# Local attention layers of a transformer block on one Trainium2 core: projections, rotation and attention merged into one loop over tiles

## The chip, the cores and the metric

The kernel runs on one core of one Trainium2 chip, in one launch. The metric is the device time of the launch in microseconds (us), as a median over runs. The engines are named as in the profile: PE (TensorE, matmuls), PEld (its weight loads), DVE (VectorE), ACT (ScalarE), POOL (GpSimd) and SP (the queue that starts the transfers). All arithmetic of the part that is changed is in 32-bit floats.

## The reference

Four sequences of 512 tokens with 128 features pass through cross attention with 16 heads (stage A), two layers of local attention with a gated feed-forward part (stage B), an autocorrelation attention (stage C), and causal attention with eight dense experts (stage D). The change touches the attention part of the two layers of stage B:

```python
def _layer(x, wqkv, qs, ksc, wo, ...):
    h = shift_token(x)
    q, k, v = jnp.split(h @ wqkv, 3, axis=-1)      # 8 heads of 64
    q = l2norm(q) * qs
    k = l2norm(k) * ksc
    q, k = rotary_xpos(q, k)
    o = local_attention(q, k, v)    # windows of 64; a query sees its own window and the one before
    x = x + o @ wo
...
bq = q.reshape(b, h, w, WINDOW, d) * QK_SCALE      # QK_SCALE = 8
sim = jnp.where(mask, -jnp.finfo(sim.dtype).max, sim)
attn = jax.nn.softmax(sim, axis=-1)
```

## The kernel before, in words

Two rounds of a loop take two sequences each; a sequence is a "stream" (0 or 1) with its own buffers and four PSUM banks. Each engine has its own instruction order, written by hand: for each stream a generator yields at named phases, and `alternate` takes one phase of stream 0, then the same phase of stream 1, and so on. An engine executes in exactly this order, and semaphores hold it where data or a buffer is not ready. A `Ring` is a list of PSUM banks that are used in turn: `take` on PE, `filled` for the reader, `emptied` for the next writer. In stage B of the kernel before, ring S has two banks (q and k products, later scores), T one (transposes) and M one (v products, later attention outputs).

Attention of a layer is done for 4 tiles of 128 tokens and 2 streams, in two loops one after the other. A run of both loops for both streams is called a pass here; there are four (2 rounds x 2 layers).

- The projection loop (phases "B qk"): PE multiplies a tile with the weights of q, k and v (L406, 128x512 each). ACT squares q and k (L819) and copies v into two layouts, `vmix` and `vnat` (L836 to L839). DVE sums the squares by head (L1116), multiplies with the rotary tables (L1124, L1128), adds the two rotated halves of q (L1109; those of k are added by POOL, L1434) and multiplies with the reciprocal norm (L1112), which POOL takes with a power (L1432). PE transposes the result (L397), and ACT copies it to `qT` and `kTz` (L824, L829, L830).
- The attention loop (phases "B s"): its unit is four heads of one tile. PE makes the scores (L525), DVE adds the mask and takes the maximum of each head in one instruction a head (L1153) and negates them (L1158), ACT takes the exponentials (L848), PE transposes them (L397), ACT copies them out (L784), PE multiplies with v (L543), DVE divides by the sums (L1141, L1142) into `o8`, PE transposes (L397), ACT copies to `oT` (L853).

Scores of a head have 64 rows of contraction. In the kernel before they are made with all 128 rows: `kTz` holds each head in a copy of its own, with zeros in the other 64 rows, which POOL clears ahead of layer 0 in each round (L1424, 4608 elements a partition). Behind the loops PE multiplies with `wo` (L416).

## Time and profile before

| | |
|---|---|
| time, median of 3 runs | 1487.76 us (1484.99 to 1490.38) |
| profiled execution, own time | 1484.99 us |
| its span in the trace | 1483.4 us |
| mean granted TensorE clock | 0.898 of full speed |
| busy: PE, DVE, ACT, POOL | 81%, 53%, 42%, 23% of the span |

The span is from the first to the last instruction; 1.6 us of the time lie around it. Busy shares are means over stages with different limits, so the prediction reads the four passes by themselves. Times are us from the start of the span; in the timeline a row gives start, duration, engine, line, operation, what it writes and reads, the count, and in brackets how long the engine was idle before it and who ended that. Rows of DVE and ACT overlap by up to 0.1 us, so the prediction counts from start to start.

### The profile page before, as it was taken

How to read it: one execution, taken by the hardware profiler on the slowest of the kernel's cores; microseconds unless marked ns; L12 is line 12 of the kernel's file. 1: busy time of each engine (PE TensorE's matmuls, PEld its weight loads, DVE VectorE, ACT ScalarE, POOL GpSimd, SP SyncE). 2: the span in 40 equal slices, each digit the busy share in tenths (PEclk: the TensorE clock that was granted, in tenths of full speed). 3: DMA queues.
4: the chain of work that ended last, by engine and by line, in shares of the span. 5: the costliest groups of instructions: out<-in, count | busy, mean ns of one | idle time of the engine just before them, and what ended most of it. 6: DMA issues, size and time to landing. Idle time of an engine off the chain costs nothing. (4 is left out here: it accounts for less than half of the span.)

```text
span 1483.4 us, 22934 instructions
## 1 busy us (share of the span) xinstructions
PE 1202.9 (81%) x8440; PEld 753.3 (51%) x8440; DVE 779.8 (53%) x2699; ACT 623.7 (42%) x1504; POOL 342.2 (23%) x376
## 2 busy tenths in 40 slices
PE   5866788678787889799958677886878868897998
PEld 3543575367434433566735435743665434335666
DVE  6777743963544851411267777448644448424112
ACT  3635653674201027333236366546742110373332
POOL 4028401820402014100040283028113020140000
PEclk9998899889788879899969988998898878798999
DMA  4000001000001000000040000010000010000000
GB/s 175 2 1 0 1 2 46 12 1 2 17 0 57 1 1 2 0 29 29 1 165 2 1 0 2 2 57 1 2 1 17 1 57 1 1 2 0 29 30 15
DMA packets 11346, 28.34 MB, mean 19 GB/s; under 512 B 3296, under 2 KB 7392, under 8 KB 10464
## 3 DMA queue, kind: packets, MB, share of 16 engines
q1 hardware_dynamic: 11232, 26.84, 5.2%
q8 instruction: 70, 1.15, 0.3%
q14 instruction: 44, 0.36, 0.1%
HBM read 25.78 MB, written 1.05 MB: 18 GB/s over the span
## 5 line engine op out<-in xcount | busy, mean ns | idle before, releaser
L406 PE MATMUL ps<-normal,place 128*128 128x512 f32 x384 | 192.8, 641 | 0.0
L416 PEld LDWEIGHTS ps<-place,region 128*128 128x128 f32 x1472 | 169.7, 192 | 15.7 <-issue 14.3
L416 PE MATMUL ps<-place,region 128*128 128x128 f32 x1472 | 170.6, 275 | 0.0
L397 PE MATMUL ps<-cs,probs 128*128 128x128 f32 (+1 forms) x640 | 106.3, 291 | 49.4 <-DVE probs L1112 29.9
L957 ACT ACTIVATE region<-ps,place 128x512 f32<-128x512 f32 x128 | 87.9, 687 | 127.8 <-PE ps L406 125.1
L1385 POOL TENSOR_SCALAR small<-mv 128x4 f32<-128x4 f32 x32 | 7.3, 229 | 560.4 <-DVE mv L995 560.4
L1343 DVE SCALAR_TENSOR_TENSOR y<-ps,gates,y 128x128 f32<-128x128 f32 x128 | 36.0, 344 | 183.1 <-PE ps L416 183.1
L397 PEld LDWEIGHTS ps<-cs,probs 128*128 128x128 f32 (+1 forms) x640 | 75.4, 149 | 102.5 <-DVE probs L1112 42.8
L406 PE MATMUL ps<-place,hT 128*128 128x512 f32 x224 | 123.3, 680 | 1.0 <-ACT hT L778 0.6
L406 PEld LDWEIGHTS ps<-normal,place 128*128 128x128 f32 x384 | 72.0, 206 | 92.6 <-issue 49.2
L798 ACT ACTIVATE probs<-probs,nm 128x77 f32<-128x77 f32 x256 | 88.4, 347 | 59.5 <-DVE nm L1087 59.2
L397 PE MATMUL ps<-cs,normal 128*128 128x128 f32 x240 | 48.9, 339 | 73.3 <-DVE normal L1000 22.1
L1279 DVE TENSOR_REDUCE region<-ps 128x2 f32<-128x768 f32 (+3 forms) x88 | 91.9, 1118 | 11.7 <-PE ps L671 11.7
L1153 DVE CUSTOM_DVE_ANT_0 probs<-ps,cs 128x128 f32<-128x128 f32 x256 | 59.1, 287 | 69.3 <-PE ps L525 69.2
L848 ACT ACTIVATE probs<-probs,nm 128x128 f32<-128x128 f32 x256 | 80.7, 390 | 34.8 <-DVE nm L1158 34.7
L1432 POOL TENSOR_TENSOR rn<-rn,mhalf 128x16 f32<-128x16 f32 x32 | 93.7, 2929 | 2.7
L935 ACT ACTIVATE probs<-ps 128x1024 f32<-128x1024 f32 (+3 forms) x44 | 28.4, 706 | 141.2 <-PE ps L694 141.2
L694 PE MATMUL ps<-region 32*128 32x128 f32 (+3 forms) x512 | 74.7, 521 | 2.8 <-DVE region L1281 2.8
L397 PEld LDWEIGHTS ps<-cs,normal 128*128 128x128 f32 x240 | 31.9, 169 | 88.5 <-DVE normal L1000 44.3
L525 PE MATMUL ps<-region 128*64 128x128 f32 x1024 | 73.3, 294 | 0.0
L1291 DVE COPY region<-ps 64x512 f32<-64x512 f32 x32 | 22.0, 689 | 97.5 <-PE ps L707 97.0
L525 PEld LDWEIGHTS ps<-region 128*64 128x64 f32 x1024 | 60.8, 147 | 9.4 <-issue 9.4
(214 smaller groups left out, 2136.3 us busy)
## 6 DMA issues: line engine op xcount, KB each, us to landing
place<-experts_in SPq DMA_DIRECT2D x16, 512.0 KB, 4.0
place<-weights SPq DMA_DIRECT2D x4, 1668.0 KB, 10.9
place<-constants SPq DMA_DIRECT2D x2, 2048.0 KB, 7.4
wt<-weights SPq DMA_DIRECT2D x2, 640.0 KB, 6.1
place<-weights SPq DMA_DIRECT2D x2, 600.0 KB, 3.9
x<-x_in SPq DMA_DIRECT2D x4, 256.0 KB, 3.6
cs<-constants SPq DMA_DIRECT2D x2, 512.0 KB, 4.9
x_result<-x SPq DMA_DIRECT2D x4, 256.0 KB, 2.5
```

The lines of the kernel that those rows point to most:

```text
L397: last = nc.tensor.transpose(bank[0:cols, i * at:i * at + rows], source(i), ident[0:rows, 0:rows])
L406: last = nc.tensor.matmul(bank[0:rows, 0:cols], lhsT, rhs, start=(i == 0), stop=(i == len(terms) - 1))
L416: last = nc.tensor.matmul(bank[:, t * cols:(t + 1) * cols], lhsT, rhs, start=(i == 0), stop=(i == len(pairs) - 1))
L525: last = nc.tensor.matmul(bank[win * WIN:(win + 1) * WIN, n * P:(n + 1) * P], st.qT[:, h // 2, q0:q0 + WIN], st.kTz[:, h, q0:q0 + P], star ...
L694: last = nc.tensor.matmul(banks[:, b, k * P:SEQ], st.kD[rows(s), g, k * P:(k + 1) * P], st.qD[rows(s), g // 2, k * P:SEQ], start=True, sto ...
L798: last = nc.scalar.activation(row, row, ACT.Exp, bias=st.nm[:, i % 2, n:n + 1], accum_out=st.sums_of[:, t % 2, 4 * g + n:4 * g + n + 1])
L848: last = nc.scalar.activation(row, row, ACT.Exp, bias=st.nm[:, i % 2, n:n + 1], scale=QK_SCALE)
L957: nc.scalar.activation(st.hid[:, e % 2, n, :], S.bank(key), ACT.Gelu, bias=fc1b[:, e, n:n + 1]).then_inc(S.empty(key), 1)
L1153: last = v.tensor_tensor_reduce(probs[:, k, n * P:(n + 1) * P], S.bank(key)[:, n * P:(n + 1) * P], mask, 1.0, SENTINEL, ALU.add, ALU.max, ...
L1279: v.tensor_reduce(out, src, X_AXIS, ALU.max, negate=True).then_inc(st.K.empty(key), 1)
L1343: last = v.scalar_tensor_tensor(out=y[:, t], in0=src[:, t * P:(t + 1) * P], scalar=st.gates[:, t, e:e + 1], in1=y[:, t], op0=ALU.mult, op1 ...
L1432: g.tensor_tensor(st.rn[:, i % 2, :], st.rn[:, i % 2, :], mhalf[:], ALU.pow).then_inc(st.norms.sem, 1)
```

## The change

The two loops become one, with seven steps of four phases. In step i, "B s" makes the scores of tile i-2 (both halves), transposes q and k of tile i-1, and transposes the attention output of tile i-3; "B qkv" makes the products of tile i; "B p" transposes the exponentials of tile i-2; "B o" makes its attention outputs. A unit is now the even or the odd heads of a tile. The parts:

- Two rings of two banks each replace S, T and M inside the loop: Q (k, q, and their transposes) and R (scores, `oT`, v, exponentials, outputs). `settle` waits for the last use of every bank where the sets of rings change.
- Scores use 64 rows: `qT[half]` and `kT[half]`, where even heads lie in partitions 0 to 63 and odd heads in 64 to 127; matmuls of the two halves alternate and write different banks. `kTz` becomes `kT`, half as large, copied by one ACT instruction a tile in place of two, and POOL clears 256 elements a partition in place of 4608.
- Squares, one of the two rotation buffers and `o8` get buffers of their own, since `probs`, `probsT` and `normal` are now in use by the attention at the same time.
- k is multiplied and rotated ahead of q. The sum of the two halves of q (L1109 before) is done right behind the rotation, not at the head of the next step. The factor 8 of the scores moves into the rotary table.

The diff, cut to its core:

```diff
-        kz, qz, vz = LHEADS * (WIN + SEQ), PAIRS * SEQ, TILES * VW
-        self.kTz = part(0, LHEADS, WIN + SEQ)
+        kz, qz, vz = PAIRS * (WIN + SEQ), PAIRS * SEQ, TILES * VW
+        self.kT = part(0, PAIRS, WIN + SEQ)
...
-        self.sq = self.probsT[:]
-        self.t1 = [self.probs[:], turned_qk[:]]
+        at = kz + qz + 2 * vz
+        self.sq = part(at, 2, 512)
+        self.t1 = [part(at + 1024, 2, 512), turned_qk[:]]
...
+        self.Q = Ring(sem, "queries_keys" + s, one[0:2])
+        self.R = Ring(sem, "local" + s, one[2:4])
...
-                            for i in range(TILES + 1):
+                            settle(S, T, M)
+                            for i in range(TILES + 3):
+                                r, u, o = i - 1, i - 2, i - 3
+                                if 0 <= u < TILES:
+                                    banks = []
+                                    for e in range(2):
+                                        reuse(st.R)
+                                        banks.append(st.R.take(("B s", l, u, e)))
+                                    pe.wait_ge(*st.Q.emptied(("B tk", l, u)))
+                                    for n in range(PAIRS):
+                                        for win in range(2):
+                                            q0 = u * P + win * WIN
+                                            for e in range(2):
+                                                half = slice(64 * e, 64 * e + 64)
+                                                last = nc.tensor.matmul(
+                                                    banks[e][win * WIN:(win + 1) * WIN, n * P:(n + 1) * P],
+                                                    st.qT[half, n, q0:q0 + WIN], st.kT[half, n, q0:q0 + P], start=True, stop=True)
+                                                if n == PAIRS - 1 and win == 1:
+                                                    last.then_inc(st.R.fill(("B s", l, u, e)), 1)
+                                if 0 <= r < TILES:
+                                    pe.wait_ge(*st.rotated.done((l, r)))
+                                    for j, name in enumerate(("B tq", "B tk")):
+                                        turn(st, (name, l, r), lambda n: st.t1[r % 2][:, j, n * P:(n + 1) * P], ring=st.Q)
+                                if 0 <= o < TILES:
+                                    pe.wait_ge(*st.R.emptied(("B o", l, o, 1)))
+                                    turn(st, ("B oT", l, o), lambda n: st.o8[:, n * P:(n + 1) * P], ring=st.R)
+                                yield ("B s", l, i)
...
+                                if i < TILES:
+                                    product(st, ("B k", l, i), [(tile(hT, i), wqkv[:, 512:1024])], ring=st.Q)
+                                    product(st, ("B q", l, i), [(tile(hT, i), wqkv[:, 0:512])], ring=st.Q)
+                                    product(st, ("B v", l, i), [(tile(hT, i), wqkv[:, 1024:1536])], ring=st.R)
+                                yield ("B qkv", l, i)
...
+                            for i in range(TILES + 3):
+                                r, u, o = i - 1, i - 2, i - 3
+                                if 0 <= r < TILES:
+                                    act.wait_ge(*st.cleared.done("B"))
+                                    for name, dst, at in (("B tq", st.qT, 0), ("B tk", st.kT, WIN)):
+                                        key = (name, l, r)
+                                        act.wait_ge(*st.Q.filled(key))
+                                        nc.scalar.activation(dst[:, :, at + r * P:at + (r + 1) * P],
+                                                             st.Q.bank(key).rearrange("p (n k) -> p n k", n=PAIRS), ACT.Copy
+                                                             ).then_inc(st.Q.empty(key), 1)
+                                if 0 <= u < TILES:
+                                    for e in range(2):
+                                        act.wait_ge(*st.maxima.done(("B", l, 2 * u + e)))
+                                        for n in range(4):
+                                            row = st.probs[:, e, n * P:(n + 1) * P]
+                                            last = nc.scalar.activation(row, row, ACT.Exp, bias=st.nm[:, e, n:n + 1])
+                                        last.then_inc(st.exps.sem, 1)
+                                if 0 <= o < TILES:
+                                    key = ("B oT", l, o)
+                                    act.wait_ge(*st.R.filled(key))
+                                    nc.scalar.activation(st.oT[:, :, o * P:(o + 1) * P], st.R.bank(key).rearrange("p (n k) -> p n k", n=PAIRS),
+                                                         ACT.Copy).then_inc(st.R.empty(key), 1)
+                                yield ("B s", l, i)
...
+                                if 0 <= u < TILES:
+                                    for e in range(2):
+                                        key = ("B s", l, u, e)
+                                        if u:
+                                            dve.wait_ge(*st.R.filled(("B p", l, u - 1, e)))
+                                        mask = c("local")[:, (0 if u == 0 else P):(P if u == 0 else 2 * P)]
+                                        scores = made(key, st.R)
+                                        for n in range(4):
+                                            last = v.tensor_tensor_reduce(
+                                                probs[:, e, n * P:(n + 1) * P], scores[:, n * P:(n + 1) * P], mask,
+                                                1.0, SENTINEL, ALU.add, ALU.max, mx[:, e, n:n + 1])
+                                        last.then_inc(st.R.empty(key), 1)
+                                        dve.wait_ge(*st.R.emptied(key))
+                                        v.tensor_scalar(nm[:, e, :], mx[:, e, :], -1.0, None, ALU.mult).then_inc(st.maxima.sem, 1)
+                                yield ("B s", l, i)
...
+                                        last.then_inc(st.Q.empty((name, l, i)), 1)
+                                    dve.wait_ge(*st.Q.emptied(("B q", l, i)))
+                                    v.tensor_tensor(st.t1[i % 2][:, 0], st.t1[i % 2][:, 0], st.t2[:, 0], ALU.add
+                                                    ).then_inc(st.queries_added.sem, 1)
+                                yield ("B qkv", l, i)
+                                yield ("B p", l, i)
+                                if 0 <= u < TILES:
+                                    if u:
+                                        dve.wait_ge(*st.R.filled(("B oT", l, u - 1)))
+                                    for e in range(2):
+                                        key = ("B o", l, u, e)
+                                        src = made(key, st.R)[:, 0:4 * VN].rearrange("p (h d) -> p h d", h=4)
+                                        link(v.reciprocal(st.rden[:, e, 0:4], src[:, :, LHD]))
+                                        v.tensor_tensor(st.o8.rearrange("p (h a d) -> p a h d", a=2, h=4)[:, e],
+                                                        src[:, :, 0:LHD], st.rden[:, e, 0:4, None].broadcast_to([P, 4, LHD]),
+                                                        ALU.mult).then_inc(st.R.empty(key), 1)
+                                yield ("B o", l, i)
...
                         pool.wait_ge(*st.ones.done("B"))
-                        g.memset(st.kTz[:], 0.0).then_inc(st.cleared.sem, 1)
+                        g.memset(st.kT[:, :, 0:WIN], 0.0).then_inc(st.cleared.sem, 1)
```

Where the order changes, PE first. In the kernel before, this is PE in the middle of the attention loop, two units (one of each stream) and the start of the next: `probs` are exponentials being transposed, `region` in L525 is `qT` and `kTz`, `normal` is `o8`.

```order
L397 MATMUL ps<-cs,probs 128x128 x4
L525 MATMUL ps<-region 64x128 x8
L397 MATMUL ps<-cs,normal 128x128 x4
L543 MATMUL ps<-region,probsT 64x96 x8
L397 MATMUL ps<-cs,probs 128x128 x4
L525 MATMUL ps<-region 64x128 x8
```

In the changed kernel this is PE in step i=3, both streams (L530 scores, L415 transposes, of q and k from `region`, of `o8` from `QT`, of exponentials from `probs`; L424 the products, L561 the attention outputs):

```order
L530 MATMUL ps<-region 64x128 x16
L415 MATMUL ps<-cs,region 128x128 x8
L415 MATMUL ps<-cs,QT 128x128 x4
L530 MATMUL ps<-region 64x128 x16
L415 MATMUL ps<-cs,region 128x128 x8
L415 MATMUL ps<-cs,QT 128x128 x4
L424 MATMUL ps<-place,hT 128x512 x6
L415 MATMUL ps<-cs,probs 128x128 x16
L561 MATMUL ps<-region,probsT 64x96 x32
```

The products of the next tile now stand between a tile's scores and the transposes of its exponentials, for both streams, and the products of both streams stand behind the transposes of stream 1, which wait for its rotation.

On ACT the kernel before does, for one tile and stream of the projection loop, this (squares, `qT`, two pieces of `kTz`, v):

```order
L819 ACTIVATE probsT<-ps 128x512 x2
L824 ACTIVATE region<-ps 128x4x128
L829 ACTIVATE region<-ps 64x4x128
L830 ACTIVATE region<-ps 64x4x128
L836 ACTIVATE region<-ps 64x8x64
```

In the changed kernel ACT does this in a full step (copies of q and k L837, exponentials L845, `oT` L850, squares L859, v L863 to L866, exponentials' transposes L872):

```order
L837 ACTIVATE region_0<-ps_0 128x4x128 x2
L845 ACTIVATE probs_0<-probs_0,nm_0 128x128 x8
L850 ACTIVATE region_0<-ps_0 128x4x128
L837 ACTIVATE region_1<-ps_1 128x4x128 x2
L845 ACTIVATE probs_1<-probs_1,nm_1 128x128 x8
L850 ACTIVATE region_1<-ps_1 128x4x128
L859 ACTIVATE region_0<-ps_0 128x512 x2
L863 ACTIVATE region_0<-ps_0 64x8x64
L866 ACTIVATE region_0<-ps_0 128x8x64
L859 ACTIVATE region_1<-ps_1 128x512 x2
L863 ACTIVATE region_1<-ps_1 64x8x64
L866 ACTIVATE region_1<-ps_1 128x8x64
```

The squares of both streams now stand behind the copies, exponentials and `oT` copies of both streams.

## Rows read from the trace of the kernel before

**Rows 1.** Stretches of the first round's layer-1 pass, and the sum over all four passes

```profile
core 0: us, PE busy (x) PEld busy (x) DVE busy (x) ACT busy (x) POOL busy (x), PEclk, DMA share, GB/s
...
255.80:310.90 55.10, 37.02 (x114) 18.17 (x114) 45.20 (x72) 35.20 (x62) 40.89 (x24) 0.85 0.08 34
310.90:359.70 48.80, 43.99 (x609) 36.69 (x608) 26.15 (x176) 34.35 (x90) 0.00 (x0) 0.96 0.01 2
...
sum 418.80, PE 325.72 PEld 218.92 DVE 285.70 ACT 275.18 POOL 171.45; mean PE 40.72 PEld 27.36 DVE 35.71 ACT 34.40 POOL 21.43
```

**Rows 2.** Timeline, DVE in the projection loop

```profile
266.48 1.23 DVE L1112 TENSOR_TENSOR probs<-probs,rn 128x1024 f32<-128x1024 f32 x1
...
267.62 1.21 DVE L1116 TENSOR_REDUCE ss<-probsT 128x16 f32<-128x1024 f32 x1
...
271.27 0.68 DVE L1109 TENSOR_TENSOR probs<-probs,normal 128x512 f32<-128x512 f32 x1
...
271.98 1.23 DVE L1112 TENSOR_TENSOR probs<-probs,rn 128x1024 f32<-128x1024 f32 x1
```

**Rows 3.** Timeline, DVE in the attention loop, one unit of each kind

```profile
187.06 0.29 DVE L1153 CUSTOM_DVE_ANT_0 probs<-ps,cs 128x128 f32<-128x128 f32 x1 [0.59 <-PE ps L525]
...
188.03 0.17 DVE L1158 TENSOR_SCALAR nm<-mx 128x4 f32<-128x4 f32 x1
...
188.11 0.18 DVE L1141 RECIPROCAL rden<-ps 128x4 f32<-128x4 f32 x1
...
188.32 0.42 DVE L1142 TENSOR_TENSOR normal<-ps,rden 128x256 f32<-128x256 f32 x1
```

**Rows 4.** Timeline, ACT in the projection loop (v, squares) and the attention loop

```profile
132.99 0.60 ACT L839 ACTIVATE region<-ps 128x512 f32<-128x512 f32 x1
...
133.48 1.08 ACT L819 ACTIVATE probsT<-ps 128x512 f32<-128x512 f32 x2
...
196.79 1.28 ACT L848 ACTIVATE probs<-probs,nm 128x128 f32<-128x128 f32 x4 [1.72 <-DVE nm L1158]
...
197.97 0.57 ACT L853 ACTIVATE region<-ps 128x512 f32<-128x512 f32 x1
...
198.45 0.58 ACT L784 ACTIVATE probsT<-ps 128x512 f32<-128x512 f32 x1
```

**Rows 5.** Timeline, PE in the attention loop, unit by unit

```profile
181.27 1.09 PE L525 MATMUL ps<-region 128*64 128x128 f32 x16
182.19 0.83 PE L543 MATMUL ps<-region,probsT 128*64 128x96 f32 x16
182.95 0.66 PE L397 MATMUL ps<-cs,probs 128*128 128x128 f32 x4
183.54 1.09 PE L525 MATMUL ps<-region 128*64 128x128 f32 x16
```

**Rows 6.** Timeline, first tile of the layer-1 pass, by engine

```profile
255.81 7.57 PE L406 MATMUL ps<-place,hT 128*128 128x512 f32 x16 [0.32 <-ACT hT L778]
...
258.46 1.22 DVE L1116 TENSOR_REDUCE ss<-probsT 128x16 f32<-128x1024 f32 x1 [3.70 <-ACT probsT L819]
...
260.11 2.93 POOL L1432 TENSOR_TENSOR rn<-rn,mhalf 128x16 f32<-128x16 f32 x1
...
263.01 1.27 POOL L1434 TENSOR_TENSOR probs<-probs,normal 128x512 f32<-128x512 f32 x1
...
267.76 1.11 PE L397 MATMUL ps<-cs,probs 128*128 128x128 f32 x4 [4.38 <-DVE probs L1112]
```

**Rows 7.** Timeline, ahead of the layer-0 pass of the first round

```profile
106.22 1.11 DVE L1000 TENSOR_SCALAR y<-x,mv,rstd 128x128 f32<-128x128 f32 x4 [0.88 <-POOL rstd L1386]
...
108.42 4.00 POOL L1424 MEMSET region<- 128x4608 f32 x1 [0.90 <-DVE region L1101]
108.46 4.35 DVE L1000 TENSOR_SCALAR y<-x,mv,rstd 128x128 f32<-128x128 f32 x3
...
112.92 1.08 PE L397 MATMUL ps<-cs,y 128*128 128x128 f32 x4 [4.39 <-issue]
```

**Rows 8.** The page's groups: scores of stage D, 32 rows each, on PE

```profile
L694 PE MATMUL ps<-region 32*128 32x128 f32 (+3 forms) x512 | 74.7, 521 | 2.8 <-DVE region L1281 2.8
```

**Rows 9.** Timeline, first exponentials of layer 1

```profile
312.18 1.28 ACT L848 ACT_TABLE_LOAD   x1
...
314.06 1.28 ACT L848 ACTIVATE probs<-probs,nm 128x128 f32<-128x128 f32 x4 [0.59 <-DVE nm L1158]
```

More of the change, by code:

```diff
@@ L82, in __init__, with settled @@
         self.at = {}
+    def settled(self):
+        took = [0] * len(self.banks)
+        for s, n in self.at.values():
+            took[s] = n + 1
+        return [(self.free[s], n) for s, n in enumerate(took) if n]
     def reused(self):
@@ L813, in stream_program @@
                                 if i < TILES:
-                                    for j, name in enumerate(("B q", "B k")):
+                                    if i:
+                                        act.wait_ge(*st.sums.done((l, i - 1)))
+                                    for j, name in ((1, "B k"), (0, "B q")):
                                         key = (name, l, i)
-                                        act.wait_ge(*S.filled(key))
-                                        if i and j == 0:
-                                            act.wait_ge(*st.sums.done((l, i - 1)))
-                                        nc.scalar.activation(st.sq[:, j, :], S.bank(key), ACT.Square).then_inc(st.squares.sem, 1)
@@ L1160, in stream_program @@
+                                yield ("B o", l, i)
                             yield ("B wo", l)
@@ L1427, in stream_program @@
                             yield ("B shift", l)
-                            for i in range(TILES + 1):
+                            for i in range(TILES + 3):
+                                yield ("B s", l, i)
                                 if i < TILES:
```

190 lines of the change are left out of this document (58 added, 132 removed).

## The prediction

> **What bounds the kernel now.** I read the table of stretches first, because busy shares over 1483 us mix four stages. A pass of the local attention takes 55.1 us for its projection loop and 48.8 us for its attention loop, 103.9 us in layer 1 of the first round, and 418.8 us for all four passes [rows 1]. The reader is to see in the two stretches which engine fills each: DVE is busy 45.2 of 55.1 us in the first, PE 44.0 of 48.8 us in the second, where DVE works only 26.2 and POOL nothing [rows 1]. Two loops with different limits, one behind the other: DVE over both has 71.4 us of work, ACT 69.6, PE 81.0. So a merged loop has room down to some 75 to 80 us, if nobody waits; whether it gets there is decided by the order of work on each engine.
>
> Then I read the timelines for the step from the start of one operation to the start of the next. DVE, a tile and stream: 1.14 us for the multiplication with the norm, 3.65 for the sum of squares and both rotations, 0.71 for the addition of q [rows 2]. A unit of the maxima takes 1.1 us from the first to the end of the negation, and a unit of the division 0.6 [rows 3]. ACT: four exponentials 1.18, a copy 0.5 to 0.6, two squares 1.08 [rows 4]. PE: scores of a unit 0.92, outputs 0.76, four transposes 0.6 with 0.66 to the end of the last [rows 5]. POOL: 3.2 us for the norm and 1.27 for the addition of k [rows 6].
>
> **The sum, step by step.** I count each step i of the new loop from the moment DVE starts on it.
>
> DVE has, per stream, 1.14 + 2 x 1.1 = 3.34 us in phase "B s", 3.65 + 0.71 = 4.36 in "B qkv", 2 x 0.6 = 1.2 in "B o"; both streams 17.8 us. It can't start "B qkv" until ACT has squared k and q of stream 0, and on ACT these squares now stand behind "B s" of both streams. That is the chain that sets a step. DVE's multiplication ends at 1.23, PE's transposes of q are there 0.7 later, at 1.95; then ACT needs per stream two copies (1.15), two units of exponentials (2.36), the `oT` copy (0.5), so 4.0, twice 8.0; and two squares, 1.1. The squares are ready at 11.1. DVE has been done with "B s" since 6.7 and idles 4.4 us; behind its wait stand the rotations of both streams, the divisions and the next step's multiplications, for which PE waits. From there 2 x 4.36 + 2 x 1.2 = 11.1 of DVE work: **a full step (i=3) takes 22.2 us**. PE's outputs of stream 0 are there by 18.7 (ACT ends the v copies of both streams at 15.8, copies two transposes in 1.0, PE makes outputs in 1.5 behind its own last transposes), before DVE asks at 19.8, and POOL ends its addition for stream 1 at 16.7 + 3.4 + 1.3 = 21.4; both are hidden, with 1 us to spare each.
>
> - i=2 has no `oT`: 22.2 - 2 x 0.5 = 21.1 us (rounded).
> - i=4 has no "B qkv". ACT ends the `oT` copies at 10.0, copies the transposes of the four units in 2.0, PE makes outputs up to 13.4, DVE divides the last: 14.1 us.
> - i=5 and i=6, to the first matmul with `wo`: scores 0.6, DVE's and ACT's chain through both streams' exponentials and `oT` copies 7.2, four copies 2.0, outputs 1.2, division 0.7, last transpose 0.6: 12.3 us.
> - i=0 and i=1, from the first product: DVE starts after 2.65, as it did [rows 6], works 2 x 4.36 on tile 0; the multiplication for stream 1 waits for POOL, which takes two tiles one behind the other: 1.2 + 2 x (3.3 + 1.3) = 10.4 after DVE's start, and is held some 0.5 more by DVE's own multiplication. All transposes must pass before the next products on PE (it is in order), so the squares of tile 1 are ready 17.2 us after DVE's start, and 2 x 4.36 of DVE work end i=1: 2.65 + 17.2 + 8.7 = 28.6 us.
>
> Together 98.3 us. In the old loop PE's transposes after a wait of 4.38 us took 1.11 us for 0.66 [rows 5, 6], since the clock had fallen to its lower level; in i=2 and i=3 the same stands on the chain, for which I add 1.2: **99.5 us a pass**. Layer 1 also needs ACT's table load of 1.28 us. It was hidden, since the exponentials waited until 314.06 anyway [rows 9]; in the new order ACT is the chain at this point, so it costs 1.3 in two passes. The four passes of before sum to 3.2 us more than 4 x 103.9 [rows 1]; layer 0 starts colder, and I leave it that. 4 x 99.5 + 2.6 + 3.2 = 403.8 us for 418.8: **-15.0 us**.
>
> The clearing by POOL is the second term. While it clears 4608 elements, DVE's normalization of stream 1 needs 4.35 us for three tiles, where four took 1.11, and PE waits 4.39 us for it [rows 7]. With 256 elements the clearing takes about 0.2, so DVE needs 0.85: -3.5 us in each round, **-7.0 us**. The Trainium skill ("SBUF — State Buffer", section "Who interferes with whom") says that DVE and GpSimd hold their shared port pair exclusively, and the loser waits for the whole instruction; by this trace that agrees (a 4.35 us DVE row beside a 4.00 us POOL row). By that rule the whole of DVE's loss goes with the clearing.
>
> The scores with 64 rows: 0.92 us a unit now; the nearest row for strips of rows that overlap is stage D's, 512 matmuls of 0.521 us each in 74.7 us, 0.146 apart, some 3.6 in flight [rows 8]. So a tile's scores lie between 2 x 0.92 = 1.84 (no gain) and half of it. In i=2 to 4 PE makes them while DVE multiplies, hidden either way; in i=5 they are exposed, worth up to 0.9 us a pass. I took the middle. The Trainium skill ("TensorEngine Tiling (Array Packing)", "Theoretical Speedup") gives up to 2x for a contraction of 64; by it the sum would be 0.4 us a pass lower. The single copy of `kT` in place of two pieces saves 0.6 us of ACT a tile and stream, which is in the chain above. Moving 8 into the table, the new buffers and k ahead of q cost nothing: the same instructions over the same sizes. `settle` waits on banks that the wait ahead of it already covers.
>
> Sum: -22.0 us on the profiled execution's 1485.0, so 1463.0. The runs shown have their median 2.8 us higher, at 1487.8; I forecast 1465 for the median.
>
> **Rivals.**
> 1. *The likeliest*: as above, a step of about 22 us on the chain DVE, PE, ACT, DVE. My handover times may be off by 0.3 us at each of some four handovers in each of the six steps that count, 4 us a pass: 1449 to 1481. Chance 0.66.
> 2. *The overlap is better.* If the squares did not wait (ACT's copies and exponentials run faster back to back than I count, or DVE's order leaves room), i=2 and i=3 fall to DVE's own 17.8 us and i=4 towards 11: 11 us less a pass, 1465 - 44 = 1421. Against it: ACT's order is fixed, its 9.1 us are rows, not waits. Half of it (1443) is possible. Chance 0.13.
> 3. *TensorE's clock falls in the merged loop*, and the change is slower. Now the projection loop has a mean granted clock of 0.85 and the attention loop 0.96 [rows 1]; the merged loop has PE waits of 2 to 3 us in every step, and in the old loop a wait of 4.38 us brought the lower of the two levels (1.2 GHz) [rows 6]. If it stays there, all of PE's rows double: scores of a tile 3.7 us, four transposes 1.1 to 1.3, and the six products 11 (eight take 7.57 us [rows 6]): the squares are ready some 3.4 later, at 14.5, outputs come only at 26, and a full step takes 29 us in place of 22; with the other steps 25 us a pass, 1565 in all. The point from which it decides is 5.6 us a pass, a quarter of this. For it: idle places; against: PE is busy about 17 of 22 us. Chance 0.15, of which 0.08 slower than before and 0.07 around it (1483 to 1492).
> 4. *The change doesn't do what it says*: POOL's clearing does not hold DVE up, or what it frees is lost to a DVE wait right behind. Then the 7.0 us stay: 1472. The bracket of PE's wait in [rows 7] speaks against it. Chance 0.06, and it lies inside rival 1's range.
>
> **How the numbers follow.** Faster by over 0.3% (under 1483.3; about what a measurement of this kernel can tell from no change): 0.64 + 0.13 + 0.06 = 0.83; within 0.3%: 0.02 + 0.07 = 0.09; slower 0.08. The range that leaves out 0.2 reaches from just beyond the half of rival 2 to the price of rival 3 at which all the gain is gone: 1440 to 1487. Between the bounds of the scores alone lie 4 us, and the likeliest case's own range is 1449 to 1481.
>
> **What the profile after would show.** Right: passes of 98 to 101 us; in a full step DVE idle about 4 us ahead of the sum of squares, released by ACT's squares, and no other DVE wait over 1 us; starts of L1150 for stream 0 22 us apart; the three-tile normalization ahead of layer 0 at 0.85 us; a tile's scores (L530) under 1.84 us. Wrong: DVE waiting for PE's scores or outputs (rival 3, with a granted clock under 0.85 in the pass), steps near 18 us (rival 2), or DVE's multiplication waiting for POOL in every step, which I hold to be hidden by 1 us only: 1 us more there would cost as much as one of my handovers.

## The result, and the profile after

The changed kernel takes 1478.73 us, median of 6 runs (1474.80 to 1480.84), the kernel before 1489.30 (1484.99 to 1490.38) beside it. The ratio is 0.9929, with a 95% interval of 0.9909 to 0.9948: 10.6 us faster. The forecast was 1465, a gain of 22 to 24 us. The direction holds and the time lies in the range, but less than half of the gain came.

The profiled execution spans 1476.2 us (1483.4 before), its mean granted clock is 0.893 (0.898 before). I look first at the four passes, from the first product to the first matmul with `wo`, in the table of stretches, as in [rows 1]:

```profile
core 0: us, PE busy (x) PEld busy (x) DVE busy (x) ACT busy (x) POOL busy (x), PEclk, DMA share, GB/s
112.56:215.92 103.36, 72.04 (x721) 51.17 (x721) 70.03 (x248) 60.40 (x142) 36.88 (x24) 0.87 0.01 1
253.40:355.38 101.98, 71.40 (x720) 52.15 (x721) 70.19 (x248) 61.47 (x143) 36.88 (x24) 0.87 0.04 15
850.69:952.92 102.23, 73.67 (x720) 52.38 (x721) 70.08 (x248) 60.69 (x142) 36.88 (x24) 0.85 0.00 1
990.54:1093.05 102.51, 72.85 (x721) 51.90 (x721) 69.93 (x248) 61.68 (x143) 36.88 (x24) 0.85 0.04 15
sum 410.08, PE 289.96 PEld 207.60 DVE 280.23 ACT 244.25 POOL 147.53; mean PE 72.49 PEld 51.90 DVE 70.06 ACT 61.06 POOL 36.88
```

The passes give back 8.7 us of 418.8, where 15.0 were forecast. No engine is near full in any of them: the two loops of [rows 1], each near the limit of one engine, have become one loop in which every engine waits.

The second term is the clearing ahead of the layer-0 pass. The timeline that answers to [rows 7], all engines, and what follows up to the first product:

```profile
108.61 0.38 POOL L1446 MEMSET region<- 128x256 f32 x1 [0.90 <-DVE region L1120]
108.65 0.86 DVE L1019 TENSOR_SCALAR y<-x,mv,rstd 128x128 f32<-128x128 f32 x3
...
109.61 1.09 PE L415 MATMUL ps<-cs,y 128*128 128x128 f32 x4 [1.36 <-issue]
...
110.80 0.59 ACT L795 ACTIVATE hT<-ps 64x512 f32<-64x512 f32 x1 [1.02 <-PE ps L415]
...
111.40 0.59 ACT L796 ACTIVATE hT<-ps 64x511 f32<-64x511 f32 x1
...
112.56 5.88 PE L424 MATMUL ps<-place,hT 128*128 128x512 f32 x9 [1.86 <-ACT hT L796]
```

DVE's three tiles take 0.86 us for 4.35, as forecast, and stream 1's transposes start at 109.61 for 112.92. But the first product starts at 112.56 for 113.79: of 3.3 us only 1.2 reach it. Before, it stood 0.87 us behind the start of the transposes (112.92 to 113.79), now 2.95, after a wait of 1.86 us for ACT's copy of *stream 1's* transposes. The product itself is stream 0's. The same place in layer 1, PE before, and then PE after:

```profile
254.86 0.63 PE L397 MATMUL ps<-cs,y 128*128 128x128 f32 x4 [0.39 <-issue]
```

```profile
250.76 0.63 PE L415 MATMUL ps<-cs,y 128*128 128x128 f32 x4 [0.40 <-issue]
253.40 5.39 PE L424 MATMUL ps<-place,hT 128*128 128x512 f32 x12 [2.01 <-ACT hT L796]
...
266.05 1.97 PE L415 MATMUL ps<-cs,region 128*128 128x128 f32 x8 [7.27 <-DVE region L1131]
...
282.61 1.97 PE L415 MATMUL ps<-cs,turned_qk 128*128 128x128 f32 x8 [6.23 <-DVE turned_qk L1131]
284.50 1.99 PE L530 MATMUL ps<-region 64*64 64x128 f32 x32
...
325.56 1.10 PE L530 MATMUL ps<-region 64*64 64x128 f32 x32 [3.08 <-DVE QT L1178]
...
337.63 4.52 PE L561 MATMUL ps<-region,probsT 128*64 128x96 f32 x64
...
351.04 2.87 PE L561 MATMUL ps<-region,probsT 128*64 128x96 f32 x64
```

Before, the first product followed 0.95 us behind (254.86 to 255.81, [rows 6]), now 2.64. The four entries cost 2 x 1.69 + 2 x 2.08 = 7.5 us. With the passes (-8.7) and the clearing (-6.6) that makes -7.8, where the two spans differ by 7.2. It closes with some luck: the stretch between the two rounds is 2.9 us longer than this account has it, and the one behind the last pass 3.1 us shorter, both with work that the change leaves alone.

The outputs of the last two tiles are 64 records each, 4.52 us once and 2.87 once. The stretches by step (i=2, i=3, then i=4 to the `wo` matmul, layer 1) show where:

```profile
326.47:355.38 28.91, 22.05 (x304) 18.72 (x297) 15.64 (x91) 18.10 (x50) 0.00 (x0) 0.88 0.01 2
...
281.33:304.83 23.50, 18.57 (x164) 14.12 (x168) 17.50 (x64) 15.67 (x35) 11.16 (x8) 0.74 0.01 1
304.83:326.47 21.64, 15.57 (x196) 11.11 (x188) 17.22 (x64) 13.94 (x34) 8.81 (x6) 1.00 0.00 1
```

The one step at full clock takes 21.64 us, and it had been forecast at 22.2. Step i=2 lacks the `oT` copy of this step, but has the table load and a clock of 0.74: 23.50.

What bounds a step is the forecast's chain. DVE in the steps 2 and 3 of layer 1; the multiplications at 281.33 and 304.83 open these steps:

```profile
281.33 1.22 DVE L1131 TENSOR_TENSOR turned_qk<-turned_qk,rn 128x1024 f32<-128x1024 f32 x1
...
293.25 1.22 DVE L1150 TENSOR_REDUCE ss<-region 128x16 f32<-128x1024 f32 x1 [4.54 <-ACT region L859]
...
304.83 1.22 DVE L1131 TENSOR_TENSOR region<-region,rn 128x1024 f32<-128x1024 f32 x1
...
315.52 1.22 DVE L1150 TENSOR_REDUCE ss<-region 128x16 f32<-128x1024 f32 x1 [4.07 <-ACT region L859]
```

DVE waits 4.54 and 4.07 us for the squares (4.4 were forecast). And ACT in between, whose rows stand without a gap from 285.22 to the squares at 292.16, is busy with both streams' exponentials, copies and, new at this place, the table load of [rows 9]:

```profile
285.22 1.28 ACT L845 ACT_TABLE_LOAD   x1
286.52 2.45 ACT L845 ACTIVATE probs<-probs,nm 128x128 f32<-128x128 f32 x8
288.87 1.05 ACT L837 ACTIVATE region<-ps 128x512 f32<-128x512 f32 x2
289.82 2.44 ACT L845 ACTIVATE probs<-probs,nm 128x128 f32<-128x128 f32 x8
292.16 1.06 ACT L859 ACTIVATE region<-ps 128x512 f32<-128x512 f32 x2
```

So there are two theories of the missing 14 us. **A, entry and clock:** the chain is as forecast; 7.5 us are the wait at each entry, and the 6.3 by which the passes exceed the forecast (410.1 for 403.8) are there because TensorE's clock is lower in the merged loop than I counted. **B, the chain itself:** steps are longer because a handover or an engine was mis-sized, DVE or the scores. The experiments also take the clearing alone and price the chain.

### The profile page after: what moved, and what is told of

It reads as the page before. It is cut to its first block and busy times, and to the rows that moved or that the text cites. A ratio compares the mean times of both kernels' runs of the same rounds, so it can differ in the third digit from the quotient of the medians.

```text
span 1476.2 us, 22858 instructions
## 1 busy us (share of the span) xinstructions
PE 1164.0 (79%) x8440; PEld 742.3 (50%) x8440; DVE 767.8 (52%) x2699; ACT 597.3 (40%) x1472; POOL 311.7 (21%) x376
## 5 line engine op out<-in xcount | busy, mean ns | idle before, releaser
L424 PE MATMUL ps<-normal,place 128*128 128x512 f32 x384 | 194.1, 645 | 0.0
L424 PEld LDWEIGHTS ps<-normal,place 128*128 128x128 f32 x384 | 72.4, 207 | 93.4 <-issue 50.2
L424 PE MATMUL ps<-place,hT 128*128 128x512 f32 x224 | 108.2, 636 | 7.7 <-ACT hT L796 7.7
L415 PE MATMUL ps<-cs,probs 128*77 128x128 f32 (+1 forms) x512 | 77.0, 280 | 38.9 <-ACT region L866 16.1
L415 PEld LDWEIGHTS ps<-cs,probs 128*77 128x77 f32 (+1 forms) x512 | 60.0, 146 | 65.7 <-issue 35.4
L845 ACT ACTIVATE probs<-probs,nm 128x128 f32<-128x128 f32 x256 | 78.2, 393 | 19.3 <-DVE nm L1146 19.2
L837 ACT ACTIVATE region<-ps 128x512 f32<-128x512 f32 x64 | 36.4, 594 | 117.3 <-PE ps L415 117.0
L1150 DVE TENSOR_REDUCE ss<-region 128x16 f32<-128x1024 f32 x32 | 38.9, 1216 | 76.0 <-ACT region L859 76.0
L424 PEld LDWEIGHTS ps<-place,hT 128*128 128x128 f32 x224 | 44.9, 208 | 59.3 <-issue 58.9
L415 PE MATMUL ps<-cs,normal 128*128 128x128 f32 x112 | 28.1, 399 | 59.1 <-DVE normal L1019 22.4
## 6 DMA issues: line engine op xcount, KB each, us to landing
place<-weights SPq DMA_DIRECT2D x4, 1668.0 KB, 11.7
```

Of the source, the lines that this page charges most:

```text
L415: last = nc.tensor.transpose(bank[0:cols, i * at:i * at + rows], source(i), ident[0:rows, 0:rows])
L424: last = nc.tensor.matmul(bank[0:rows, 0:cols], lhsT, rhs, start=(i == 0), stop=(i == len(terms) - 1))
L837: nc.scalar.activation(dst[:, :, at + r * P:at + (r + 1) * P], st.Q.bank(key).rearrange("p (n k) -> p n k", n=PAIRS), ACT.Copy).then_inc(s ...
L845: last = nc.scalar.activation(row, row, ACT.Exp, bias=st.nm[:, e, n:n + 1])
L1150: v.tensor_reduce(st.ss[:, i % 2, :], st.sq.rearrange("p a (h d) -> p (a h) d", d=LHD), X_AXIS, ALU.add).then_inc(st.sums.sem, 1)
```

## The experiments

Each kernel was timed beside the kernel before, and each ratio is to that one. A difference of a few us between two of the changed kernels is safer from their ratios than from their medians.

### Entry: no empty phase in step 0

In step 0 phase "B s" is empty on all four engines, but the tour still visits both streams in it, so PE passes stream 1's wait for ACT's copies of its transposes (with `settle` behind it) ahead of stream 0's products.

```diff
-                                yield ("B s", l, i)
+                                if i:
+                                    yield ("B s", l, i)
```

> The changed kernel, but step 0 has no phase "B s" of its own: after the shift, stream 0 goes straight on to its products. Theory 1 (the loop's new first phase makes PE pass stream 1's wait for its shifted input before stream 0's products): the first product of a pass starts 1.7 us earlier in layer 1 (2.64 us behind stream 1's transposes now, 0.95 in the kernel before) and about as much in layer 0; four passes, 6 to 8 us less than the changed kernel's 1478.7, so about 1471 to 1473. Rival (what starts earlier waits for something else: the reciprocal norms on POOL, or the squares): the first product is earlier, but the second step is not, and the time stays at 1477 to 1480.

Measured: 1467.01 us, ratio 0.9847 (0.9817 to 0.9876), 11.7 us below the changed kernel. PE:

```profile
109.89 1.08 PE L415 MATMUL ps<-cs,y 128*128 128x128 f32 x4 [1.35 <-issue]
110.77 7.78 PE L424 MATMUL ps<-place,hT 128*128 128x512 f32 x12
```

The product follows 0.88 us behind the start of the transposes, as before the change (0.87); in layer 1 it is 1.26 us, where it was 0.95 before and 2.64 in the changed kernel. The gain is larger than these 7 us of waits. Part of the rest is that the end of a pass came to a better clock: in layer 1 its last steps, the same instructions, take 27.1 us for 28.9:

```profile
321.20:348.29 27.09, 20.30 (x316) 16.84 (x308) 15.54 (x91) 18.10 (x50) 0.00 (x0) 0.95 0.01 2
```

The clock is 0.95 for 0.88, and both tiles' outputs take 2.9 us where one took 4.52. The edit touches nothing in those steps. It isn't so in every pass: in layer 0 of the second round they take 28.9 us at a clock of 0.88.

### The clearing, put back and taken away alone

First, the changed kernel, whose POOL clears as much as before (4352 elements for 256), all the rest left:

```diff
+        self.kTq = part(0, kz + qz)
-                        g.memset(st.kT[:, :, 0:WIN], 0.0).then_inc(st.cleared.sem, 1)
+                        g.memset(st.kTq, 0.0).then_inc(st.cleared.sem, 1)
```

> The changed kernel, but POOL clears 4352 elements a partition ahead of layer 0 (kT and qT) in place of 256, as many as before but for 6%. Theory (the clearing stops DVE's normalization of stream 1): the three-tile row grows from 0.86 us to about 4.1, the pass starts 3.1 to 3.4 us later in both rounds, +6 to +7 us: about 1485. Rival (what the smaller clearing freed was lost again at the shift): +2 to +3 us only, about 1481.

Measured: 1484.56 us, ratio 0.9969 (0.9949 to 0.9990), 5.8 us above the changed kernel. Its timeline:

```profile
108.32 3.79 POOL L1447 MEMSET region<- 128x4352 f32 x1 [0.90 <-DVE region L1121]
108.36 4.14 DVE L1020 TENSOR_SCALAR y<-x,mv,rstd 128x128 f32<-128x128 f32 x3
...
112.61 1.09 PE L416 MATMUL ps<-cs,y 128*128 128x128 f32 x4 [4.18 <-issue]
```

DVE's loss is back, 4.14 us beside a memset of 3.79. Then the other way round: the kernel before, whose POOL waits for stream 1's normalization before it clears.

```diff
+                        pool.wait_ge(*streams[1].normed.done("B"))
```

> The kernel before, with one edit: POOL clears kTz only after DVE has normalized stream 1, so that the clearing no longer stops it; both clearings then end by about 118 us, where POOL's first norm starts at 119. Theory: the clearing's part of the change is had without the merged loop, 3.3 us in each round, 1481 to 1483 for 1488.4, and what the merging of the loops itself gives is the small rest of the change, 3 to 4 us. Rival (the clearing is worth 2 us or less once POOL's first norm waits for it, and the merged loop gave the rest): 1485 to 1488.

Measured: 1482.97 us, ratio 0.9956 (0.9940 to 0.9972), 0.44% or 6.6 us faster than the kernel before. DVE, POOL and PE:

```profile
108.55 0.86 DVE L1000 TENSOR_SCALAR y<-x,mv,rstd 128x128 f32<-128x128 f32 x3
...
109.53 7.82 POOL L1425 MEMSET region<- 128x4608 f32 x2 [1.92 <-DVE y L1000]
...
110.39 4.47 PE L406 MATMUL ps<-place,hT 128*128 128x512 f32 x5
```

The first product starts at 110.39 for 113.79. Of the change's 10.6 us the clearing therefore makes some 6 to 7; the merged loop gives 0.9929 / 0.9956 = 0.9973, 4 us, where it was to give 15. By the two intervals that 4 may be anything from 0 to 8.

### The clock, kept up by work that nothing needs

PE repeats stream 1's product for v 7 times in step 0 and 6 times in step 1, and makes the outputs of step 3 twice. It writes the same values into the bank that the real product or output then takes, so results stay what they were.

```diff
+                                    for again in range(st.index * (7, 6, 0, 0)[i]):
+                                        if again == 0:
+                                            reuse(st.R)
+                                        nc.tensor.matmul(st.R.banks[len(st.R.at) % 2], tile(hT, i), wqkv[:, 1024:1536], start=True, stop=True)
...
-                                        for n in range(4):
+                                        for n in [n for a in range(1 + (i == 3)) for n in range(4)]:
```

> The changed kernel with work added on PE alone where it idles: stream 1's v product is done 8 times over in step 0 and 7 times in step 1 (6 and 5 us more of PE work ahead of the transposes of the next step), and the outputs of step 3 twice (2.8 us). The results are the same. Theory 2 (PE's idle time ahead of the transposes lets the clock fall to its lower level, and the transposes, scores and outputs behind it are on the path): eight transposes in steps 1, 2 and 4 take 1.1 us in place of 1.97, the scores 1.1 in place of 1.98, and the pass is 2 to 4 us shorter; 8 to 16 us less, 1463 to 1471. Rival (clock is no cost there, PE has slack): no change or, since the added work delays the real one, 0 to 4 us more, 1478 to 1483.

Measured: 1464.47 us, ratio 0.9852 (0.9820 to 0.9884), 14.3 us less than the changed kernel by the medians and 11.5 by the ratios, with *more* work on PE. The mean clock is 0.919 for 0.893, and the layer-1 pass takes 99.2 us at 0.97:

```profile
249.07:348.26 99.19, 79.06 (x810) 54.02 (x811) 69.76 (x248) 61.13 (x143) 36.87 (x24) 0.97 0.04 15
```

PE's transposes in the steps 1 and 2:

```profile
261.72 1.09 PE L415 MATMUL ps<-cs,region 128*128 128x128 f32 x8 [1.25 <-DVE region L1135]
...
277.68 1.09 PE L415 MATMUL ps<-cs,turned_qk 128*128 128x128 f32 x8 [1.08 <-DVE turned_qk L1135]
278.70 1.10 PE L530 MATMUL ps<-region 64*64 64x128 f32 x32
```

Eight transposes take 1.09 us for 1.97, scores 1.10 for 1.99. PE waits 1.1 to 1.3 us ahead of them, where it waited 6.2 to 7.3. The Trainium skill ("TensorE: Matmul & The Clock Gate", section "Why this matters for your kernels") advises against idle gaps of PE between bursts of matmuls because of the lower clock; this trace agrees, with 1.97 us behind the gap and 1.09 without it.

This trace also tests the forecast's sum with the clock taken out. The layer-0 pass of the first round, by step (i=0 and 1, i=2, i=3, then i=4 to the `wo` matmul), for which 28.6, 21.1, 22.2 and 26.4 were forecast:

```profile
113.87:143.00 29.13, 26.96 (x98) 12.70 (x98) 19.81 (x35) 12.53 (x23) 16.90 (x11) 0.92 0.00 0
143.00:163.71 20.71, 14.40 (x180) 10.09 (x172) 17.24 (x63) 15.20 (x36) 11.16 (x8) 1.00 0.01 2
163.71:185.35 21.64, 17.98 (x252) 13.58 (x244) 17.21 (x63) 13.95 (x34) 8.81 (x6) 1.00 0.01 2
185.35:211.85 26.50, 18.75 (x305) 15.62 (x297) 15.51 (x91) 18.00 (x50) 0.00 (x0) 1.00 0.01 2
```

No stretch is off by more than 0.6 us. The four passes add to 394.2 us, and the forecast without its two terms for the clock (1.2 a pass, and 3.2 for layer 0) has 395.8. In the changed kernel they add to 410.1: the clock costs at least 15.8 us there, 4 a pass, where the forecast held 4.8 + 3.2 = 8.0. That leaves little for theory B.

### Scores twice

```diff
-                                    for n in range(PAIRS):
-                                        for win in range(2):
+                                    for again, n, win in [(a, n, w) for a in range(2) for n in range(PAIRS) for w in range(2)]:
```

> The changed kernel, but PE makes the scores of each tile twice over (the same matmuls again, same banks), so that they take about 1.96 us a tile, a little more than at the old width (1.84). Theory (the 64-row scores are hidden behind DVE's multiplication in steps 2 to 4 and exposed only in step 5): 0.9 us more in step 5 and up to 0.9 where stream 1's scores are already late, 1 to 2 us a pass, +4 to +8 us: 1483 to 1487. Rival A (scores cost nothing anywhere): 1479. Rival B (the halved scores are what the change gains by: every tile's scores are on the path, eight tiles a pass): +7 us a pass, about 1506.

Measured: 1481.75 us, 3.0 above the changed kernel by the medians, ratio 0.9977 (0.9952 to 1.0002), 7 by the ratios. A tile's scores are then 64 records in 1.98 us. The loss fits the exposed place at the end of a pass (0.9 us more, once or twice in each of four passes: 3.5 to 7 us). Step 3 takes 21.64 us in the first pass, as in the changed kernel, so the scores are hidden there, and theory B finds no support in them. The added scores also raise the clock at the end of the passes (0.95 for 0.88), so that the price is what is left after that gain.

### The table load earlier

In layer 1, ACT takes one exponential of one element at the end of step 0, when it waits anyway.

```diff
+                                    if i == 0 and l == 1:
+                                        nc.scalar.activation(st.small[:, 7:8], mhalf[:, 0:1], ACT.Exp)
```

> The changed kernel, but in layer 1 ACT takes one exponential of one element at the end of its work on tile 0, so that the table load (1.28 us) falls into ACT's wait of step 0. Theory (in the merged loop the load stands on the chain of step 2 of layer 1): 1.3 us a pass in two passes, -2 to -3 us: about 1476. Rival (hidden as before): 1478 to 1479. The difference is near what five rounds can tell, so the row of step 2 in the trace decides: DVE's wait for stream 0's squares 4.54 us now, 3.3 by the theory.

Measured: 1472.65 us, ratio 0.9899 (0.9872 to 0.9926), 6.1 us less by the medians and 4.5 by the ratios. ACT and then DVE:

```profile
259.27 1.28 ACT L868 ACT_TABLE_LOAD   x1
```

```profile
293.13 1.22 DVE L1152 TENSOR_REDUCE ss<-region 128x16 f32<-128x1024 f32 x1 [3.11 <-ACT region L859]
```

DVE's wait in step 2 falls by 1.43 us (4.54 to 3.11), twice in the kernel: 2.9 us. The load was on the chain, as forecast. What the kernel gains beyond that, 1.6 to 3 us, this trace can't place: it is of the fastest execution, 1465.41 us, of a kernel whose slowest took 1476.83. In it the outputs at the end of the layer-1 pass take 2.87 us in both tiles, for 4.52 and 2.87.

### The squares ahead of the other stream

This prices the chain. The products of k and q and their squares move from phase "B qkv" to the end of the same stream's "B s", so that ACT squares stream 0's tile before it turns to stream 1's exponentials. PE, and the same on ACT:

```diff
-                                yield ("B s", l, i)
                                 if i < TILES:
                                     product(st, ("B k", l, i), [(tile(hT, i), wqkv[:, 512:1024])], ring=st.Q)
                                     product(st, ("B q", l, i), [(tile(hT, i), wqkv[:, 0:512])], ring=st.Q)
+                                yield ("B s", l, i)
+                                if i < TILES:
                                     product(st, ("B v", l, i), [(tile(hT, i), wqkv[:, 1024:1536])], ring=st.R)
```

> The changed kernel, but the products of k and q and ACT's squares of them stand at the end of phase "B s" of their own stream, ahead of stream 1's copies and exponentials. Theory (DVE's wait for the squares, 3.6 to 4.5 us in each of steps 1 to 3, is ACT's order, not ACT's load): squares of stream 0 are ready about 7.1 us into a step in place of 11; DVE instead waits some 1.5 us for stream 1's scores, since PE makes two products ahead of them; a full step falls from 21.6 to 19.5 or 20 us, step 1 by about 1.5 us, and the entry of the pass by 1.7 us as in the run without the phase: 6 to 7.5 us a pass, 24 to 30 us in all, 1449 to 1455. Rival (ACT is full: squares moved ahead push the exponentials and outputs back by as much): steps stay near 21.6, only the entry gains, about 1471.

Measured: 1448.34 us, ratio 0.9734 (0.9706 to 0.9762), 30.4 us less than the changed kernel. It repairs the entry too, since phase "B s" of step 0 is no longer empty on PE, and stream 0's first products come ahead of stream 1's wait; against the first experiment, timed together with it, it is 18.7 us less. DVE in the steps 1 and 2:

```profile
131.94 1.22 DVE L1152 TENSOR_REDUCE ss<-region 128x16 f32<-128x1024 f32 x1 [3.91 <-ACT region L859]
...
147.47 0.29 DVE L1143 CUSTOM_DVE_ANT_0 probs<-ps,cs 128x128 f32<-128x128 f32 x1 [2.23 <-PE ps L530]
...
149.55 1.21 DVE L1152 TENSOR_REDUCE ss<-region 128x16 f32<-128x1024 f32 x1
```

From step 2 on DVE waits for the squares no more: at 149.55 they are there. It waits for PE's scores instead, 2.23 us, since PE now makes stream 0's products ahead of stream 1's scores. The layer-0 pass takes 95.7 us for 103.4, and step 3, at full clock in both kernels, 18.9 for 21.6. The chain that the prediction named did set the step.

### The squares ahead, with the clock kept up

The squares' edit as above, and v repeated, without the second outputs:

```diff
+                                    for again in range(st.index * (7, 4, 0, 0)[i]):
```

> The kernel with the squares moved ahead (1448.3) and the added PE work of the clock experiment in steps 0 and 1 only (stream 1's v product 8 and 5 times). Clock theory: the transposes and first products of steps 1 and 2 (1.97, 3.78, 1.97, 2.56 us now) run at the upper level, 1 + 1.9 us in step 1 and 1.5 in step 2 come off the chain: 2 to 4 us a pass, 1432 to 1440. Rival (the two experiments gain by the same wait, DVE's for the squares): 1446 to 1450.

Measured: 1435.45 us, ratio 0.9644 (0.9622 to 0.9666), 12.9 less than with the squares alone; the clock is 0.917 for 0.899. DVE's wait for the squares in step 1 falls from 3.91 to 1.65. So the clock costs about as much here as with the squares behind. And with the clock kept up in both, the chain can be priced without it: steps 1, 2 and 3 of the first pass take 14.1, 18.8 and 18.9 us, where the changed kernel with v and the outputs repeated has 16.0, 20.7 and 21.6.

### The scores ahead too

With the squares ahead, both streams' scores come in a phase of their own ahead of "B s", on all four engines, so that DVE's maxima needn't wait for them. Behind PE's scores of a stream, and at the step's start on the others:

```diff
+                                if 0 <= u < TILES:
+                                    yield ("B c", l, i)
```

> The kernel with the squares moved ahead, and PE's scores of both streams in a phase of their own ahead of "B s", so that stream 1's scores no longer stand behind stream 0's products. DVE's waits for them (2.23, 1.37 and about 1.3 us in steps 2 to 5) should go: 3.5 to 4.5 us a pass, 14 to 18 us in all, 1430 to 1435, if DVE is what limits these steps. Rival (ACT limits them: 17 us of its work in a step of 19): DVE waits for squares or outputs instead and half or less is left, 1440 to 1448.

Measured: 1441.30 us, ratio 0.9686 (0.9664 to 0.9708), 7.0 less than with the squares ahead alone, and half of what I expected. DVE's 2.23 us wait for scores is gone; in its place stand several small ones, for squares and outputs:

```profile
164.88 1.22 DVE L1158 TENSOR_REDUCE ss<-region 128x16 f32<-128x1024 f32 x1 [0.30 <-ACT region L863]
```

### All of it

The edits above together: squares and scores ahead, v repeated 7 and 4 times, the table early.

```diff
+                                    yield ("B c", l, i)
...
+                                    for again in range(st.index * (7, 4, 0, 0)[i]):
...
+                                        nc.scalar.activation(st.small[:, 7:8], mhalf[:, 0:1], ACT.Exp)
```

> Squares and products of k and q moved ahead, scores of both streams in a phase of their own, the added PE work of steps 0 and 1, and the early table load, all in one. If the four act on different waits, their gains add: 1448.3, less 13 for the clock, 7 for the scores, 3 to 6 for the table: 1422 to 1427. If the clock's and the scores' gain are partly the same wait (stream 1's scores come late because they run at the lower clock), 1428 to 1433.

Measured: 1433.84 us, ratio 0.9630 (0.9607 to 0.9653). It can't be told from the kernel with squares ahead and v repeated (0.9644); together they are the fastest versions here, 3.6% below the kernel before. Gains of single edits don't add up: PE now waits for ACT's copies in front of its products,

```profile
144.50 3.70 PE L424 MATMUL ps<-place,hT 128*128 128x512 f32 x8 [1.41 <-ACT region L846]
```

and at the end of the pass DVE waits 5.35 us for the outputs, which no edit here has touched:

```profile
186.61 0.18 DVE L1191 RECIPROCAL rden<-ps 128x4 f32<-128x4 f32 x1 [5.35 <-PE ps L568]
```

### Entry and clock together

The first edit and the repeated work (v and the outputs of step 3), on the changed kernel, with its chain left as it is. It asks whether these two alone account for the missing 14 us.

```diff
+                                if i:
+                                    yield ("B s", l, i)
...
+                                    for again in range(st.index * (7, 6, 0, 0)[i]):
```

> The changed kernel without the phase in step 0 and with the added PE work on steps 0, 1 and 3. If entry and clock together are why the forecast missed, the time is what the sum had without the 1.2 us a pass for the clock, or below: 1458 or less; by adding the two measured gains (11.7 and 14.3 us) 1453. If they overlap (both act on the first transposes), 1456 to 1462.

Measured: 1457.94 us, ratio 0.9790 (0.9761 to 0.9820), 20.8 us below the changed kernel. The single gains are 11.7 and 14.3, together 26; some 5 of it they share. The trace shows the entries' gain in full, and the passes at 399.0 us, 4.7 above those with the repeated work alone: in layer 1 the clock is 0.93 for 0.97. With both repaired, the kernel is 7 us beyond the forecast's 1465. That is what the forecast itself held for the clock: without these 8.0 us it says 1457.

## Why the prediction was right or wrong

**Right: what sets a step.** The chain from DVE's multiplication over PE, ACT's copies and exponentials to the squares and back to DVE's rotations. Step i=3 takes 21.6 to 22.0 us in the four passes for 22.2, DVE idles 3.2 to 4.5 us ahead of the sum of squares in the steps 2 and 3 for 4.4, and taking the squares out of the chain gives 19 us. With the clock kept up, the steps and the passes are those of the sum (394.2 for 395.8 us). Rival 2, steps near 18 us, did not occur; only the kernel with the squares ahead comes near it, at 18.9.

**Right: the clearing.** 3.5 us at DVE's row, forecast and seen (4.35 to 0.86); 5.8 and 6.6 us by the two experiments, for 7.0. Of rival 4 the first half falls. The second half came true in another place: in the changed kernel 2.1 of the 3.3 us are lost again right behind, to PE's wait at the entry and not to one of DVE.

**Right: scores hidden and the table load exposed**, in layer 1 only (DVE's wait down 1.43 us when it is moved, for 1.3).

**Wrong, first: the entry in step i=0.** The prediction says that `settle` "waits on banks that the wait ahead of it already covers" and puts it at nothing. For a stream by itself that holds. But the streams take turns on one engine that works in order, and the new phase "B s", which does nothing in step 0, ends with a turn: stream 1's wait for its own transposes now stands ahead of stream 0's products. I took the sum "from the first product" and so never asked when that product starts. The wait named there costs nothing indeed; it is the one ahead of it, in stream 1's turn, that holds PE. It is 1.7 to 2.1 us an entry, 7.5 us in all, shown by the row and by the edit that takes it away.

**Wrong, second: the size of the clock's term**, "for which I add 1.2" a pass. I had read one row, 4 transposes at 1.11 for 0.66 [rows 6], and put the same on two steps. In fact more of PE's work behind such a wait runs low: eight transposes (1.97 us for 1.09), scores (1.99 for 1.10) and the first products. So do some of the outputs at the end of the pass (4.52 us for 2.87), though no such wait stands close ahead of them. In layer 1 of the first round, steps i=2 and i=4 to i=6 take 23.5 and 28.9 us; forecast were 21.1 + 1.3 and 14.1 + 12.3 = 26.4, together 3.6 less. Steps i=0 and i=1 take 27.9 us there, but 30.4 to 31.0 in the three other passes, at a clock of 0.78, for 28.6. In all four passes the clock costs at least 15.8 us, where the two terms had 8.0. Rival 3 named the mechanism and asked 5.6 us a pass for all the gain to go. It came at part of its price, and its sign nearly so: the passes' clock is 0.85 to 0.87.

The sum of the passes is 410.1 for 403.8: 7.8 us too little for the clock, 1.6 too much elsewhere. With +7.5 for the entries these are the 14 us.

**Wrong, in the working.** 1463.0 + 2.8 is 1465.8, and 1465 was put down. Four handovers of 0.3 us in six steps are up to 7.2 us a pass, and the sum of rival 1 takes 4. Neither decides anything. Of the signs, the passes were to take 98 to 101 us and take 102.0 to 103.4, and in one of the four steps i=3 DVE waits 1.1 us for PE's scores, where no other wait over 1 us was to stand.

**What stays open.** The first edit gave some 4 us more than its own rows, and the early table 1.6 to 3. For the first edit the trace shows part of it as a higher granted clock at the end of the passes, but not what puts a low stretch there in one kernel and not in the other: PE's wait ahead of it, the one before the scores at 325.56, is 3.08 us in both. So no single gain of under some 5 us in these experiments is safely that of its edit by the time alone.

## What to carry to other kernels

Where streams take turns by phases on engines that work in order, look at the first and the last step of a merged loop: a phase that is empty there still hands the engine over, and the other stream's wait lands ahead of work that was ready. Where a chain through several engines sets the step, put the producer that it needs (here two squares) ahead of the other stream's work on that engine. And sum the price of TensorE's lower clock over everything that stands behind a gap, not over the first row.
